# Layer-norm rows, position sums and routing parts set at other places in the order of the pieces of an attention and MoE tower

### Which function is being tuned?

```python
h = emb[x] + pos_enc                                   # (4, 512, 256)
n = layernorm(h)
q, k, v = split(n @ c_attn_w.T + c_attn_b)             # 16 heads of 16
q, k, v = q @ q2l.T + b, k @ kv2l.T + b, v @ kv2l.T + b   # latent size 32
q, k = rope(q), rope(k);  q = q @ wqk.T + b
att = softmax(causal(q @ k.T / sqrt(32)))
h = h + (att @ v @ l2o.T + b) @ cproj_w.T + cproj_b
n = layernorm(h)
scores = sigmoid(n @ router.T)                         # 16 experts in 4 groups
# bias; the best 2 groups; the best 4 experts in them; weights normalised, times 2.5
h = h + sum_e combine[:, e] * mlp_e(n) + mlp_shared(n) # silu(gate) * up, then down; inner size 128
```

### Which lines change?

In phase 3, the second half of the norm's statistics of batch b + 2 goes from 0.49 to 0.40 of the group. Its normalised rows, which stood at 0.70 of phase 3, now stand at 0.01 of the next group (phase 0 of the next batch), behind that group's `maxT` and first `max` piece. The position sum of GpSimd and its bias go along, to 0.40, 0.62 and 0.72 of phase 0. The rows of the second norm go from 0.94 of phase 1 to 0.01 of phase 2, and the transposes of `x2T` a little later with them. The routing's parts 2 to 5 of phase 2 (`route` 1 to 4) and the three of phase 3 stand earlier in their groups. The work itself is the same.

```diff
         if phase == 3 and b + 2 < B:
-            extras += [(0.02, ("stats", "norm1", b + 2, 0)), (0.49, ("stats", "norm1", b + 2, 1)),
-                       (0.70, ("xnorm", "norm1", b + 2)),
-                       (0.80, ("bias", b + 2, 0)), (0.90, ("bias", b + 2, 1))]
-            if b + 3 < B:
-                extras.append((0.73, ("embed", b + 3)))
+            extras += [(0.02, ("stats", "norm1", b + 2, 0)), (0.40, ("stats", "norm1", b + 2, 1))]
+        if phase == 0 and 1 <= b < B - 1:
+            extras.append((0.01, ("xnorm", "norm1", b + 1)))
+            if b + 2 < B:
+                extras.append((0.40, ("embed", b + 2)))
+            extras += [(0.62, ("bias", b + 1, 0)), (0.72, ("bias", b + 1, 1))]
         if b >= 1:
             extras += [[(0.77, ("yT", b - 1, 0)), (0.95, ("yT", b - 1, 1))],
                        [(0.30, ("cproj", b - 1, 0)), (0.50, ("cproj", b - 1, 1)), (0.56, ("stats", "tail", b - 1, 0)),
-                        (0.67, ("stats", "tail", b - 1, 1)),
-                        (0.94, ("xnorm", "tail", b - 1))],
-                       [(0.07, ("x2T", b - 1, 0)), (0.12, ("x2T", b - 1, 1)), (0.31, ("router", b - 1))]
-                       + [(at, ("route", b - 1, k)) for k, at in enumerate((0.35, 0.65, 0.72, 0.93, 0.99))],
-                       [(at, ("route", b - 1, k)) for k, at in ((5, 0.55), (6, 0.72), (7, 0.89))]][phase]
+                        (0.67, ("stats", "tail", b - 1, 1))],
+                       [(0.01, ("xnorm", "tail", b - 1)), (0.15, ("x2T", b - 1, 0)), (0.20, ("x2T", b - 1, 1)),
+                        (0.29, ("router", b - 1))]
+                       + [(at, ("route", b - 1, k)) for k, at in enumerate((0.37, 0.41, 0.45, 0.66, 0.74))],
+                       [(at, ("route", b - 1, k)) for k, at in ((5, 0.08), (6, 0.16), (7, 0.24))]][phase]
```

### What does the profiler show before the change?

How to read it: one execution, slowest core, us unless ns; L and a number is a source line. 1 busy time by engine, 2 the same in 40 slices (tenths; PEclk the granted TensorE clock), 3 DMA queues, 4 the chain that set the end, 5 groups by cost and what they waited for, 6 DMA issues and landing times. The chain is left out here.

```text
span 624.9 us, 11650 instructions
## 1 busy us (share of the span) xinstructions
PE 543.7 (87%) x3814; PEld 432.3 (69%) x3814; DVE 420.9 (67%) x916; ACT 272.6 (44%) x529; POOL 259.3 (41%) x250
## 2 busy tenths in 40 slices
PE   4868999979999979999988879678899999999950
PEld 3656666657676656776666645667799999999940
DVE  6676765676677956869486477448745567854872
ACT  2121245344454434444453349245556556664310
POOL 6825342370422413404127746000876156502773
PEclk9777799989998989999798775788999999999985
DMA  7359679789397783995848756143688689855642
GB/s 231 114 74 129 89 140 175 143 141 162 57 184 134 101 151 89 169 163 102 157 79 178 256 179 240 35 135 121 204 277 270 188 225 287 267 170 154 188 127 76
DMA packets 71896, 99.36 MB, mean 159 GB/s; under 512 B 8320, under 2 KB 51872, under 8 KB 71840
## 3 DMA queue, kind: packets, MB, share of 16 engines
q1 hardware_dynamic: 62336, 72.66, 54.9%
q0 software_dynamic: 6912, 18.88, 9.9%
q10 hardware_dynamic: 2592, 7.08, 3.2%
HBM read 35.55 MB, written 37.75 MB: 117 GB/s over the span
## 5 line engine op out<-in xcount | busy, mean ns | idle before, releaser
L962 DVE TENSOR_REDUCE rowmax<-bank 128x1 f32<-128x512 f32 (+3 forms) x176 | 108.1, 635 | 54.1 <-PE bank L681 53.7
L816 ACT ACTIVATE probs<-bank 128x512 f32<-128x512 f32 x160 | 93.6, 599 | 94.1 <-PE bank L702 92.5
L1392 PE MATMUL bank<-wall,xb_hi 128*128 (+1 forms) x512 | 99.1, 292 | 6.8 <-DVE xb_lo L1342 4.2
L700 PE MATMUL bank<-qstack,kstack 97*128 97x512 f32 (+3 forms) x256 | 92.7, 414 | 7.5 <-DMA qstack<-rowmaxT 6.4
L554 POOL TENSOR_TENSOR prod<-prod 128x512 f32<-128x512 f32 x28 | 35.1, 1275 | 150.2 <-DVE prod L943 150.2
L679 PE MATMUL bank<-kstack,qstack 96*128 96x512 f32 (+3 forms) x256 | 92.0, 405 | 3.6 <-DVE rowmax L962 3.1
L1392 PEld LDWEIGHTS bank<-wall,xb_hi 128*128 128x128 f32 x512 | 81.9, 197 | 9.0 <-issue 8.9
L1293 POOL DMA_INDIRECT xg_dram<-xrow,slot x64 | 63.1, 986 | 39.7 <-DVE slot L1258 20.7
L1392 PE MATMUL bank<-wall,xb_lo 128*128 (+1 forms) x256 | 73.8, 288 | 0.0
L679 PEld LDWEIGHTS bank<-kstack,qstack 96*128 96x128 f32 x256 | 52.8, 209 | 21.7 <-DVE rowmax L962 14.4
L1406 DVE TENSOR_TENSOR hs<-bank,hs 128x256 f32<-128x256 f32 x64 | 27.0, 422 | 54.2 <-ACT hs L1401 53.0
(11 more groups left out here) (177 smaller groups left out, 1178.9 us busy)
## 6 DMA issues: line engine op xcount, KB each, us to landing
xg_dram<-zrow SPq DMA_DIRECT2D x48, 256.0 KB, 9.0
xg<-xg_dram SPq DMA_DIRECT2D x48, 256.0 KB
y_dram<-ysb SPq DMA_DIRECT2D x48, 256.0 KB, 3.3
qstack<-qlat_hi SPq DMA_DIRECT2D x32, 256.0 KB, 7.1
kstack<-krope_hi SPq DMA_DIRECT2D x64, 128.0 KB, 5.0
wraw<-in_experts ACTq DMA_DIRECT2D x18, 384.0 KB, 5.9
qstack<-qlat_lo SPq DMA_DIRECT2D x16, 256.0 KB, 9.4
kstack<-krope_lo SPq DMA_DIRECT2D x32, 128.0 KB, 4.5
```

What stands on the lines that cost most here:

```text
L700: nc.tensor.matmul(bank[:, col:col + T - P * j], kstack[g % NSTACK][:, h, j * P:(j + 1) * P], qstack[g % NSTACK][:, h, j * P:T], start=Tru ...
L816: nc.scalar.activation(probs[:, k % P_SLOTS, :], st_banks[k % 3][:], ACT.Exp, scale=SCORE_SCALE).then_inc(st_exp, 1)
L962: nc.vector.tensor_reduce(rowmax[:, h0:h0 + heads, i], mx_banks[k % 2][:, 0:heads * width].rearrange("p (h w) -> p h w", h=heads), AX_X, A ...
L1392: mm = nc.tensor.matmul(bank[:, k * GU:(k + 1) * GU], lhs, moving(n, k, first, offsets), start=(j == 0), stop=(j == len(terms) - 1))
```

### What were the times without the change?

| | of the profiled execution |
|---|---|
| its own time | 626.82 us |
| span of the trace | 624.9 us |
| TensorE matmul busy | 543.7 us (87%) |
| VectorE busy | 420.9 us (67%) |
| ScalarE busy | 272.6 us (44%) |
| GpSimd busy | 259.3 us (41%) |

### What did the forecast say?

TensorE was taken to bound the attention, except where row maxima come late at the ends of groups 3 and 7. Gains of 9 us and perhaps 0.5, less 1.5, net about 8 us: 618.5 us, range 614 to 623.5.

### What happened to the run time?

Slower: a run takes 2.2% more time than it did.

The changed kernel takes 640.52 us, the median of four runs (635.89 to 649.23), against 626.4 us before: the ratio is 1.0216, with an interval of 1.0171 to 1.0262. The profiled execution is the quickest of the four.

What follows compares the result with a forecast made beforehand.

Steps and rivals of the forecast that it cites:

- The gaps at the ends of groups 3 and 7: TensorE's waits there vanish: 3.2 us plus 1.3 us of clock in group 3, 3.3 plus 1.2 in group 7, together 9 us.
- The norm rows fit where they now stand: Behind the first maxima of groups 4 and 8, rows at 1.4 us each mostly fit, with GpSimd idle.
- The second norm's rows give nothing: Their 1.38 us leave a place where TensorE did not wait, so moving them gains nothing.
- Moving the routing parts of phase 2 gives 0.5 us: Moving the 1.34 us operation at 203.31, which holds up group 7's maxima a little, gives perhaps 0.5 us.
- The early routing parts of phase 3 cost 1.5 us in group 7: At group 7's start VectorE is already full, 18.91 of 23.00 us, so 1.5 us is taken off.
- The strongest way to the other side: Early routing and moved rows hold up both maxima banks, six places, 12 us against 9 gained, about 629 us; slower: 0.05.

### Why was the prediction wrong?

The forecast was 618.5 us, faster, and the kernel came out at 640.52 us, slower. The main cause is the placing of the routing's last three parts (5, 6 and 7) at 0.08, 0.16 and 0.24 of phase 3, that is, at the start of groups 7 and 11 of the 16 attention groups: with these three numbers alone put back, the changed kernel took 620.16 us, and with these three alone moved, the kernel before took 637.09 us.

- **The gaps at the ends of groups 3 and 7, where TensorE waited for row maxima behind the norm rows, close: right.** With all routing parts at their old places, and only the norm rows and what hangs on them moved, the kernel took 619.24 us against 626.05. The forecast counted 9 us; by the lengths of groups it is 2.44 + 1.39 us for groups 3 and 4 and 2.48 + 1.40 us for groups 7 and 8, 7.7 us. The clock behind the gaps was sized well (1.3 us and 1.2 us forecast); the waits were sized 0.8 us too high each. In group 3 of the changed kernel a wait of 0.67 us for a row maximum appears at 128.96 us, beside the statistics that moved forward to 0.40.
- **The norm rows fit where they now stand, behind the first maximum: right.** Four rows take 1.37 us there instead of 5.23 and 3.16 us, and groups 4 and 8 became shorter.
- **The second norm's rows give nothing: half right.** Group 5, which they left, went from 18.06 to 17.76 us in the changed kernel. But where they and the transposes behind them went they cost something, which the forecast put at nothing: with all routing at its old places, groups 6 and 10 took 25.59 and 25.65 us instead of 24.26 and 22.65. TensorE is idle there for 1.28 and 1.34 us instead of 0.43 and 0.42, with a wait of 0.78 and 0.77 us for VectorE in front of a transpose that the kernel before doesn't have, and is busy 0.48 and 2.08 us longer on as many matmuls (170).
- **Moving the routing parts of phase 2 gives 0.5 us: not borne out.** The operation that ran beside a GpSimd operation before, 1.34 us, runs beside one again at the new place, 1.25 us. What changed is the order: before, it stood between the transposition of the maxima (203.10 us) and their copy (205.01 us), and now the copy comes 0.3 us behind the transposition. With all the rest alike, groups 6 and 7 together took 39.86 us with this move and 41.04 us without, groups 10 and 11 38.81 and 41.00; but in group 14 it brought a wait of 3.19 us for a row maximum, and the stretch behind the last copy was 5 us longer, which no run explains. The whole kernels took 620.16 and 619.24 us.
- **The early routing parts of phase 3 cost 1.5 us in group 7: the step that failed.** The forecast saw that VectorE is full in that group, and took off 1.5 us for it in one group, with no term for the waiting and the clock behind it. In fact groups 7 and 11 lose 6.48 and 7.85 us against the kernel with the parts put back, and the sum did not count group 11 at all. Three things make it up. The parts stand between row maxima, which VectorE reduces out of two banks that TensorE needs back for the next scores, so they turn into waiting: 3.14 us more idle time in group 7. Part 7, four small operations, stands just behind the second half of the rope, which starts GpSimd's sums; beside these two of its four operations take 1.21 and 1.03 us instead of 0.17 and 0.23. And behind the wait TensorE ran 6.81 us at a granted clock of 0.50, which costs 3.34 us of group 7. With the parts at 0.08, 0.12 and 0.16, so that part 7 stands ahead of that rope half, the meeting is gone and the work is left: group 7 was still 20.96 us long, and the kernel took 632.5 us. This order gave back 1.7 us of the 6.5; the rest goes with the early work and the clock behind it.
- **The strongest way to the other side was named, with a wrong size.** The forecast's way was that early routing and norm rows hold up the two banks, at 2 us in six places, to 629 us. The routing did it in two groups at 6.5 and 7.9 us, and with a wait of 3.1 us in group 14; the largest wait that the moved norm rows brought is 0.8 us, in groups 6 and 10.

On the meeting with GpSimd the Trainium skill (SBUF — State Buffer, "SBUF: two separate sides") says that VectorE and GpSimd share one pair of ports, that a VectorE operation in a mode that uses both ports, or with two inputs in SBUF, and a GpSimd operation take it as an exclusive lock, and that the loser stands still for the whole instruction; two inputs count only against a GpSimd operation that reads SBUF. The durations agree, though no trace shows the mode: the tensor_scalar at 209.43 us ends at 210.64 us, close to half of the two sums that began at 209.35 us and took 2.48 us, and the operation with two inputs at 210.88 us ends at 211.91 us, with the second sum at 211.83 us. On the clock the Trainium skill (TensorE: Matmul & The Clock Gate, "Part 1: The HAM clock gate") says that this gate passes one of two levels only, 1.2 or 2.4 GHz; the windows agree, 1.00, 0.50 and 1.00 in the three stretches of group 7.

Not settled: group 14 took 24.54 us before and 27.62 us with the three parts of phase 3 alone moved, though in the latter its pieces stand as before: there TensorE waits 3.23 us (1.73 before) for the DMA that carries the maxima, and the granted clock is 0.61 (0.72 before), and no run shows why. So its length in the changed kernel, 26.21 us, isn't explained by the wait for a row maximum alone. The stretch behind the last copy of maxima ranges from 251.6 to 257.0 us over the six traces, in no order with the change. Two other runs of the changed kernel lie 3.4 and 5.8 us above its profiled one; what differs there no trace shows.

### What carries over to other kernels?

Where an engine hands buffers back to another, as VectorE does here with the two banks of maxima, the price of work put between two hand-overs was what TensorE then waited and the clock that it lost behind that (3.14 and 3.34 us in group 7), not the work's own time; so a place must be looked at bank by bank, with the order of pieces just ahead and behind. To put VectorE's small operations "ahead of" a GpSimd operation, look for what starts that operation: here the pieces right behind the rope half that released GpSimd's sums (it ended at 209.27 us, they began at 209.35) met them. And a change of several moves is worth trying move by move: here one list of three numbers lost 20 us and hid a gain of 6 to 7.

### What did the runs show of the hardware that was not expected?

- The lower clock came after smaller waits too. In group 7, waits of 1.56 and 0.52 us with a few matmuls between them were followed by the same 3.34 us of longer matmuls as one wait of 3.15 us behind one of 0.63: the busy time is 18.74 us in both and 15.40 us at the full clock. So shortening the wait from 3.78 to 2.08 us bought back the wait alone. Not every such wait did this: with the three parts of phase 3 put back, group 10 had waits of 0.77 and 1.58 us, 9.5 us apart, and a granted clock of 1.00 throughout.
- A VectorE operation on four columns (0.17 us by itself) took 1.21 us beside a GpSimd sum, while the reciprocal on the same four columns, right behind it, took 0.18 us although GpSimd's second sum had begun.
